# Issuing the four probability-times-value steps of a head group in one block of a transformer layer kernel

### Which function is being tuned?

```python
h1 = ln(x);  x = attn(h1, h1,  q1, k1, v1, o1_w, o1_b) + x
h2 = ln(x);  x = attn(h2, ctx, q2, k2, v2, o2_w, o2_b) + x     # ctx: 512 tokens of width 192
h3 = ln(x);  a, g = split(h3 @ ff_w1 + ff_b1)                  # 2 x 1280
y  = (a * gelu(g)) @ ff_w2 + ff_b2 + x

# attn, per head
sim = q @ k.T * 16 ** -0.5
out = softmax(sim) @ v
```

### What does the change do?

Each of the five groups of a phase gets the same places: all four steps after the pair at 10. Before, the steps stood at three or four different places between 8 and 15. The order of the remaining work on every engine stays, save for the copy and the store of the outputs, which follow the last step's place.

```diff
-PV_AT = {0: (10, 12, 15, 15), 1: (9, 10, 13, 13), 2: (9, 11, 13, 13), 3: (8, 10, 11, 13), 4: (8, 9, 9, 11)}
+PV_AT = {g: (10, 10, 10, 10) for g in range(NG)}
```

### What does the profiler show before the change?

How to read it: one execution, slowest core, us unless ns; L and a number is a source line. 1 busy time by engine, 2 the same in 40 slices (tenths; PEclk the granted TensorE clock), 3 DMA queues, 4 the chain that set the end, 5 groups by cost and what they waited for, 6 DMA issues and landing times.

```text
span 321.8 us, 6608 instructions; the slowest of 8 cores (311.1 to 321.8 us)
## 1 busy us (share of the span) xinstructions
PE 288.4 (90%) x1895; PEld 203.9 (63%) x1895; DVE 172.7 (54%) x331; ACT 162.8 (51%) x310; POOL 91.1 (28%) x117
## 2 busy tenths in 40 slices
PE   0499389999999999899999898999897999999995
PEld 0266277685666667556667454666464878988884
DVE  3872133487777885387875375678902236421111
ACT  6562101278877746755757752669955434212111
POOL 5537200002303023901023960004501232411211
PEclk9999955569999999999999996899999999999999
DMA  6999940210001120710000705222240000010001
GB/s 164 291 281 231 213 101 1 61 39 19 19 19 40 15 87 23 145 76 17 4 19 10 146 5 190 95 84 69 73 134 2 0 2 0 3 43 0 3 0 41
DMA packets 13326, 22.26 MB, mean 69 GB/s; under 512 B 4148, under 2 KB 7724, under 8 KB 13292
## 3 DMA queue, kind: packets, MB, share of 16 engines
q1 hardware_dynamic: 12156, 19.61, 22.9%
q0 software_dynamic: 1136, 2.23, 3.3%
HBM read 12.08 MB, written 1.74 MB: 43 GB/s over the span
## 4 chain that ended last, share of the span: by engine, by line
PE 78%; DMA 10%; issue 4%; DVE 4%; ACT 2%; SPq 0%; POOLq 0%; POOL 0%; ACTq 0%; DVEq 0%
PE ps L325 26%; PE ps L551 16%; PE ps L581 12%; PE ps L563 12%; DMA ks<-sq_v 6%; PE ps L742 5%; DMA xs<-x 2%; DMA qs<-rows 2%; PE ps L594 2%; PE ps L507 1%; PE ps L500 1%; DVE nm L1001 1%; PE ps L522 1%; PE ps L602 1%; PE ps L610 1%
## 5 line engine op out<-in xcount | busy, mean ns | idle before, releaser
L1001 DVE TENSOR_REDUCE nm<-ps 128x1 f32<-128x512 f32 x160 | 103.3, 685 | 48.9 <-PE ps L551 47.7
L817 ACT ACTIVATE pr<-ps 128x512 f32<-128x512 f32 x160 | 89.9, 597 | 46.7 <-PE ps L563 43.3
L551 PE MATMUL ps<-ks,qs 96*128 96x512 f32 x160 | 74.2, 482 | 9.2 <-DMA ks<-sq_v 6.0
L563 PEld LDWEIGHTS ps<-qs,ks 97*128 97x128 f32 x320 | 59.4, 198 | 17.3 <-issue 11.1
L563 PE MATMUL ps<-qs,ks 97*128 97x256 f32 x320 | 67.4, 297 | 3.3 <-DMA qs<-rows 2.0
L551 PEld LDWEIGHTS ps<-ks,qs 96*128 96x128 f32 x160 | 32.1, 208 | 29.6 <-issue 28.3
L581 PE MATMUL ps<-pr,v 128*17 128x256 f32 x640 | 47.9, 393 | 0.3 <-ACT pr L817 0.3
L325 PE MATMUL ps<-h,wah 128*128 128x256 f32 x200 | 43.4, 302 | 0.0
L325 PEld LDWEIGHTS ps<-h,wah 128*128 128x128 f32 x200 | 30.1, 188 | 6.1 <-issue 0.8
L919 ACT ACTIVATE gate<-ps,small_sb 128x256 f32<-128x256 f32 x20 | 9.4, 473 | 43.2 <-PE ps L325 43.1
L325 PE MATMUL ps<-h,wal 128*128 128x256 f32 (+1 forms) x120 | 31.2, 314 | 0.0
(11 more groups left out here) (128 smaller groups left out, 360.3 us busy)
## 6 DMA issues: line engine op xcount, KB each, us to landing
war<-wa SPq DMA_DIRECT2D x6, 640.0 KB, 4.8
wbr<-wb SPq DMA_DIRECT2D x2, 800.0 KB, 4.6
outs<-onraw SPq DMA_DIRECT2D x8, 128.0 KB, 2.4
qs<-sq POOLq DMA_DIRECT2D x16, 64.0 KB, 3.5
wqk1r<-wqk SPq DMA_DIRECT2D x3, 320.0 KB, 10.1
qs<-sq SPq DMA_DIRECT2D x14, 64.0 KB, 2.7
ks<-sq_v SPq DMA_DIRECT2D x3, 256.0 KB, 7.2
ks<-sq_pr SPq DMA_DIRECT2D x3, 256.0 KB, 6.5
```

Of the source, the lines that this page charges most:

```text
L551: nc.tensor.matmul(ps[:, turn_bank("smax", i, qt), :], qs[0:STACK, h, toks], keys_of(p)[0][0:STACK, h // 2, :], start=True, stop=True).the ...
L563: ins = nc.tensor.matmul(ps[:, scores_bank(i, pair), (kt % 2) * HALF:(kt % 2) * HALF + HALF], keys_of(p)[0][0:ROWS, h // 2, kt * P:kt * P ...
L817: nc.scalar.activation(pr_pairs[pair][:, i % ring, :, :].rearrange("p k n -> p (k n)"), ps[:, scores_bank(i, pair), :], ACT.Exp, scale=SCA ...
L1001: nc.vector.tensor_reduce(nm[:, G % 2, qt, j:j + 1], ps[:, turn_bank("smax", i, qt), :], AX_X, ALU.max, negate=True).then_inc(smax_used, 1)
```

### How fast was the old version?

| what | value |
|---|---|
| time, median of 2 runs | 327.55 us (326.83 to 328.27) |
| profiled execution, own time | 323.54 us |
| its span on the slowest core | 321.8 us |
| TensorE matmul busy | 288.4 us (90%) |
| VectorE / ScalarE / GpSimd busy | 172.7 / 162.8 / 91.1 us |
| attention stage, 66 to 248 us: TensorE busy | 171.5 of 182.0 us |
| same stage: VectorE / ScalarE busy | 122.2 / 121.4 us |
| value matmuls (L581), 640 records | 47.9 us busy |
| score pairs (L563), 320 records | 67.4 us busy |
| tiles for the maxima (L551), 160 records | 74.2 us busy |
| reductions for the maxima (L1001), 160 | 103.3 us busy |
| exponentials (L817), 160 | 89.9 us busy |
| TensorE waits for the maxima's DMA | 2.0 us in 2 waits |

### Faster or slower?

Slower: a run takes 1.4% more time than it did.

| | before | one block |
|---|---|---|
| time, median | 326.37 us | 330.58 us |
| ratio to before, 95% interval | | 1.0144 (1.0086 to 1.0203) |
| mean span of the eight cores | 317.2 us | 323.8 us |
| mean granted TensorE clock of these cores | 0.951 | 0.937 |
| TensorE at half clock, 2 x (1 - clock) x span | 31 us | 41 us |

Times are medians of all executions. The three lower rows are means over 12 executions of the changed kernel and 43 of the kernel before, which was measured again beside the experiments. The ratios leave out executions in which one half of the chip was slower at a lower clock or the time was over 1.5% above the kernel's fastest, and the means leave out one of the kernel before with a clock near 0.87 on four cores.

What follows compares the result with a forecast made beforehand. TensorE was taken as the busy engine, the kernel nearly balanced on the 4.3 us way of the row maxima through ScalarE and a DMA. The sum 327.5 - 6 + 5 + 2 gave about 328 us, range 321 to 335.

Steps and rivals of the forecast that it cites:

- The ceiling: Attention stage, TensorE: 19 blocks instead of 61, 42 fewer entries at about 0.36 us, at most 15 us of work saved.
- the maxima's DMA as the limit of the plain groups: Maxima's way from transposes through ScalarE and a DMA to the scores takes 4.3 us, making the plain groups' period 7.4 us.
- The groups that were to keep their gain: About seven groups with a projection, query tiles or several transposes in the stretch keep 0.7 to 1.0 us each: 6 us.
- The other two terms: About ten plain groups, period 7.4 against some 6.9 us: 5 us lost; two groups without maxima work ahead: 2 us lost.

### Why was the prediction right in its outcome and wrong in its mechanism?

The time was forecast at 328 us in a range of 321 to 335, likeliest within 2% of before; it came to 330.58 us, a ratio of 1.0144 (1.0086 to 1.0203). The forecast that the saved entries would be given back holds. How they are given back was named wrongly, and that the sum of the terms came so close is in part luck: as shown below, each term of the sum was off.

- **The ceiling: right, never reached.** The value steps of a head group, four of them, stood in three or four places; each place where TensorE goes over from scores to values is an entry. One step alone costs 0.77 us between two pairs of scores and one more step in the block 0.41, so that an entry costs 0.36 and 42 entries fewer (19 for 61) save 15 us at the most. The four-step block measured 2.05 us, as this predicts. The Trainium skill ("TensorEngine Tiling (Array Packing)", Key Properties) says that a change of tiling mode drains TensorE. The trace agrees on the place: the extra time sits at the edges of a block, not in its steps. That the drain makes up the 0.36 us no run here shows.
- **The step that failed: the maxima's DMA as the limit of the plain groups.** The forecast took 4.3 us from the transposes of the maxima to the scores behind their DMA as a fixed price, and so a period of 7.4 us in about ten plain groups. The first plain group after the change went that way in 3.1 us without a wait, and TensorE waited for this DMA 0.7 us in all on core 0, against 2.0 us before. A kernel with the block one pair later, inside that stretch, should have taken 322 us by this rule and took 342.38 us. The 4.3 us came from one stretch in which TensorE waited; one row was taken for the rule.
- **What took its place: lost cover. This is the main cause.** Counted between the maxima's transposes, with the shortest of the eight cores for each piece, the attention stage went from 171.7 to 174.7 us, although 42 entries fewer take 15.1 us out of it at 0.36 each: by this estimate 18.1 us came back. The old table put value steps where TensorE would else wait: two behind the output projection, two between the transposes and the next query tiles, the others between pairs that run faster (0.47 us) than the exponential (0.60) and the reduction (0.68) can follow. In one block the pairs stand 0.55 us apart, TensorE waits 0.98 us for a reduction behind the projection and 0.70 us for features ahead of the query tiles, and its recorded waits on one core rise from 9.4 to 15.2 us (the rest is not in these records). With steps put back at the first two of these places the stage took 170.7 us, with eight entries more. With steps back in the stretches without maxima tiles as well, 35 entries in place of 61, it took 168.2 us and the kernel 323.03 us, 1.0% under the 326.14 us of the kernel before, measured beside it (medians of all executions). The merge was not the fault, the places were. The same single block one pair later, with no entry more, cost 12 us more; the maxima's transposes then waited 8.7 us for a reduction that the block had covered.
- **The groups that were to keep their gain did not.** About seven groups with a projection or query tiles in them were put down with 6 us saved. From one maxima transpose to the next the projection's stretch went from 10.47 to 10.63 us, though it holds one step and three entries less, 1.5 us of work at the prices above; the query tiles' went from 11.61 to 12.53 with the same amount of work. The five stretches of these two kinds became 2.2 us longer in all. The rule "much work, so no wait" failed, since that work is a chain through VectorE and ScalarE.
- **The other two terms missed as well.** The eleven plain stretches became 2.8 us longer, where the forecast had 5 us. The two stretches without maxima tiles, put down with 2 us lost, became 1.3 us shorter. But six steps and ten entries left these two, 6.1 us of work at the prices above, so that 4.8 us came back here.
- **A term was missing: the clock.** The mean granted clock fell from 0.951 to 0.937, 9.6 us more at half clock, which goes with 3.6 of the 6.6 us of added mean span. The forecast had it at zero. With group 2 alone at its old places, and all else in one block, the time at half clock was 3.5 us less, worth 1.3 us, the stage 0.5 us shorter, and the kernel took 327.97 us.
- **How far the pace of the consumers goes.** With exponentials and reductions cut to half their columns, one block and the old places ended level, 319.66 and 318.87 us, where pace alone would have put one block 8 us or more ahead. The stage with one block was 3.0 us longer than with the old places at full size and 2.4 us shorter with the cut, so the pace explains at most 5.4 us, and not all of the 15 that were to be saved.

Not settled: the stage of the best kernel is 3.5 us shorter than before, where 26 fewer entries would save 9.4 us at 0.36 each. The price of an entry was read between two pairs of scores in plain groups only. In the two stretches without maxima tiles seven steps took 11.84 and 12.34 us in six blocks and 12.38 and 12.66 us in three, so an entry there saved nothing, and 3.0 of the missing 5.9 us lie there. How much of the 18.1 us is therefore waiting, and how much a price that is too high elsewhere, stays open. Also open is what exactly brings the clock down: it stayed low in a kernel with steps put back behind the projection and ahead of the query tiles (326.99 us), and score pairs computed twice in the idle stretches only moved its falls. In the profiled execution of the changed kernel six of eight cores also fall between 219 and 232 us, against three in the kernel before, and no run was aimed at these.

### What carries over to other kernels?

Before small pieces of work are merged to save their edges, look at what stands on either side of each: a piece between two dependent stages is cover, and its edge is a low price for it. Merge where the neighbours keep TensorE busy anyway, keep the pieces behind every chain that goes through another engine, and compare the distance of neighbouring pieces with the time of their consumers. Take a latency from several rows, and from rows in which nothing waited.

### What did the runs show of the hardware?

The TensorE clock reacts to small changes of order. These are four neighbouring windows of the kernel after, core 0, between two phases (length, then busy us of TensorE matmul, weight load, VectorE, ScalarE, GpSimd; granted clock; DMA share; GB/s):

```profile
182.00:184.00 2.00, 1.56 (x18) 1.15 (x10) 0.00 (x0) 1.54 (x5) 2.00 (x5) 1.00 0.58 97
184.00:186.00 2.00, 1.27 (x8) 0.83 (x7) 0.00 (x0) 1.53 (x4) 1.99 (x4) 1.00 0.35 62
186.00:188.00 2.00, 2.00 (x10) 1.31 (x12) 0.95 (x2) 1.24 (x3) 2.00 (x2) 0.51 0.21 62
188.00:190.00 2.00, 2.00 (x28) 0.91 (x24) 0.44 (x1) 0.44 (x1) 2.00 (x2) 0.64 0.02 4
```

TensorE was busy for 2.83 of 4 us, and then, fully busy, got the lower of its two levels, 1.2 GHz. In the stretch between maxima transposes around 130 us a fall costs 1.6 us: 11.4 us on the cores without one and 13.0 us on those with one. Kernels with equal instructions had between 31 us (before) and 48 us (the block one pair later, which also waits the most) at half clock, by the places of 320 small matmuls alone.
